# A decoder layer of three blocks: the attention keys' split moved beside the state space, and the last softmax sums inverted in SBUF

## The diff under test

The keys are split in the state space: in each half of a round (4 steps) one piece of 128x256 is loaded, its `hi` is made by ScalarE at the end of step 2 or 6 (behind that step's weight splits), its `lo` by GpSimd at the end of the same step, and both are stored. 32 pieces make the 16 key tiles. For the buffer `kpart` the ring `xs` shrinks from 4 to 3. The attention prepares queries only. The last tile's sums are inverted where they lie, 128x512 in two halves of 128x256, and its scaling, addition and store go by the same halves.

```diff
@@ state_space @@
-        xs = sb("xs", [P, 4, CHUNK], F32)
+        xs = sb("xs", [P, XS, CHUNK], F32)
+        kpart = sb("kpart", [P, 2, E // 2], F32)
...
+                    if s % HPG == 0:
+                        u, at = key_part(g, s)
+                        after(sp, k_st, 32 * u)
+                        sp.dma_start(kpart[:, 0, :], sh.d_ctx[at]).then_inc(k_ld, 16)
+                    if s % HPG == 3:
+                        u, at = key_part(g, s)
+                        sp.wait_ge(klo_ok, u + 1)
+                        for part in range(2):
+                            sp.dma_start(sh.d_k[part][at], kpart[:, 1 - part, :]).then_inc(k_st, 16)
...
-                        if known(first, s, 4):
-                            act.wait_ge(skip_ok, k - 3)
-                        act.activation(xs[:, s % 4, :], cb[:, :], ACT.Tanh).then_inc(tanh_ok, 1)
+                        if known(first, s, XS):
+                            act.wait_ge(skip_ok, k - XS + 1)
+                        act.activation(xs[:, k % XS, :], cb[:, :], ACT.Tanh).then_inc(tanh_ok, 1)
...
                         for kind, t, gg in splits(g, s, last):
                             split(kind, t, gg, first and gg is g)
+                        if s % HPG == 2:
+                            u, _ = key_part(g, s)
+                            act.wait_ge(k_ld, 16 * (u + 1))
+                            act.activation(kpart[:, 1, :].bitcast(F32R), kpart[:, 0, :], ACT.Copy).then_inc(khi_ok, 1)
...
+                    if not tail and s % HPG == 2:
+                        u, _ = key_part(g, s)
+                        pool.wait_ge(khi_ok, u + 1)
+                        a = kpart[:, 0, :]
+                        pool.tensor_tensor(a.bitcast(F32R), a, kpart[:, 1, :], ALU.subtract).then_inc(klo_ok, 1)
@@ cross_attention @@
                     if more:
-                        low(1, *ahead(g, s, 2))
                         invert(*ahead(g, s, 2))
...
-                        if j == 1 and more:
-                            high(1, *ahead(g, s, 2))
...
-                straight(step, NS, ROUNDS, 4)
+                straight(step, NS, ROUNDS, 3)
                 for i in range(2):
-                    sp.wait_ge(o_st[i], 16 * NS * ROUNDS // 2)
+                    c = slice(i * E // 2, (i + 1) * E // 2)
+                    sp.wait_ge(o_ok, LAST + i + 1)
+                    sp.dma_start(sh.d_x2[LAST * P:(LAST + 1) * P, c], o[:, LAST % 2, c]).then_inc(o_st[LAST % 2], 16)
...
+                for i in range(2):
+                    c = slice(i * E // 2, (i + 1) * E // 2)
+                    pool.wait_ge(recip_ok, LAST + i + 1)
+                    pool.tensor_tensor(o[:, p, c], pv[:, p, c], rsum[:, p, c], ALU.mult).then_inc(scaled_ok, 1)
+                    pool.wait_ge(scaled_ok, LAST + i + 1)
+                    pool.tensor_tensor(o[:, p, c], o[:, p, c], sh.acc[:, LAST - HT, c], ALU.add).then_inc(o_ok, 1)
...
+                dve.wait_ge(sum_rd, LAST + 1)
+                dve.wait_ge(scaled_ok, LAST - 1)
+                for i in range(2):
+                    c = slice(i * E // 2, (i + 1) * E // 2)
+                    dve.reciprocal(rsum[:, p, c], ssum[:, p, c]).then_inc(recip_ok, 1)
```

More of the change, by code:

```diff
@@ L659, in state_space @@
     RING = 4
+    XS = 3
     SPLITS = {0: [("w", 4, 0), ("w", 5, 0)], 1: [("w", 6, 0), ("w", 7, 0)], 5: [("o", 0, 0), ("o", 1, 0)],
@@ L727, in state_space @@
         q_rows, q_hi = [raw[:, i, :] for i in range(2)], [raw[:, 2 + i, :] for i in range(2)]
-        k_rows, k_hi = [csl[:, i, :] for i in range(2)], [csl[:, 2 + i, :] for i in range(2)]
-        q_ld, k_ld = [sem(f"q_rows_loaded{i}") for i in range(2)], [sem(f"k_rows_loaded{i}") for i in range(2)]
+        q_ld, k_ld = [sem(f"q_rows_loaded{i}") for i in range(2)], sem("k_rows_loaded")
         xstat_ok, xvare_ok, xrstd_ok = sem("q_stats_done"), sem("q_variance_ready"), sem("q_rstd_ready")
         xn_ok, qhi_ok, qlo_ok = sem("q_normalised"), sem("q_hi_ready"), sem("q_lo_ready")
-        khi_ok, klo_ok, part_st = sem("k_hi_ready"), sem("k_lo_ready"), sem("parts_stored")
+        khi_ok, klo_ok, part_st, k_st = sem("k_hi_ready"), sem("k_lo_ready"), sem("parts_stored"), sem("k_parts_stored")
         woutv = sh.d_woutT.rearrange("p e -> (p e)")
@@ L756, in slot_of, with key_part @@
             return nth(kind, t, 0) % RING
+        def key_part(g, s):
+            u = 2 * g + s // HPG
+            return u, (slice(u // 2 * P, (u // 2 + 1) * P), slice(u % 2 * E // 2, (u % 2 + 1) * E // 2))
         def splits(g, s, last):
@@ L859, in _ @@
                     sp.dma_start(q_rows[i], sh.d_x1[i * P:(i + 1) * P, :]).then_inc(q_ld[i], 16)
-                sp.wait_ge(fall_ok, NFALL * NS * R)
                 for i in range(nx):
[L862 to L868, removed]
+                    sp.wait_ge(qlo_ok, i + 1)
+                    for part, tile in enumerate((q_hi[i], q_rows[i])):
+                        sp.dma_start(sh.d_q[part][i * P:(i + 1) * P, :], tile).then_inc(part_st, 16)
+                sp.wait_ge(k_st, 32 * 2 * R)
+                sp.wait_ge(part_st, 32 * nx)
             @block.tensor
@@ L920, in step @@
                         for i in range(NT):
-                            mm = pe.transpose(b_turn[:, i * P:(i + 1) * P], xs[:, s1 % 4, i * P:(i + 1) * P],
+                            mm = pe.transpose(b_turn[:, i * P:(i + 1) * P], xs[:, (k - 1) % XS, i * P:(i + 1) * P],
                                               sh.ident[:, :])
@@ L1030, in step @@
                             split(kind, t, gg, first and gg is g)
+                        if s % HPG == 2:
+                            u, _ = key_part(g, s)
+                            act.wait_ge(k_ld, 16 * (u + 1))
+                            act.activation(kpart[:, 1, :].bitcast(F32R), kpart[:, 0, :], ACT.Copy).then_inc(khi_ok, 1)
                 straight(step, NS, R, 3)
-                for i in range(nx):
-                    act.wait_ge(k_ld[i], 16)
-                    act.activation(k_hi[i].bitcast(F32R), k_rows[i], ACT.Copy).then_inc(khi_ok, 1)
                 for i in range(nx):
@@ L1078, in step @@
                             pool.tensor_tensor(sqsum[:, :], sqsum[:, :], sq[:, :], ALU.add).then_inc(sum_ok, 1)
+                    if not tail and s % HPG == 2:
[3 more added lines that the diff above has]
+                        pool.tensor_tensor(a.bitcast(F32R), a, kpart[:, 1, :], ALU.subtract).then_inc(klo_ok, 1)
                 straight(step, NS, R, 3)
-                for i in range(nx):
-                    pool.wait_ge(khi_ok, i + 1)
-                    pool.tensor_tensor(k_rows[i].bitcast(F32R), k_rows[i], k_hi[i], ALU.subtract).then_inc(klo_ok, 1)
                 if nx:
@@ L1130, in step @@
                         dve.wait_ge(tanh_ok, k + 1)
-                        dve.scalar_tensor_tensor(out=xs[:, s % 4, :], in0=xs[:, s % 4, :], scalar=1.0,
+                        dve.scalar_tensor_tensor(out=xs[:, k % XS, :], in0=xs[:, k % XS, :], scalar=1.0,
                                                  in1=cb[:, :], op0=ALU.add, op1=ALU.mult).then_inc(xs_ok, 1)
@@ L1153, in step @@
                             dve.wait_ge(sum_ok, k - 3)
-                        dve.scalar_tensor_tensor(out=hf[:, s2 % 2, :], in0=xs[:, s2 % 4, :],
+                        dve.scalar_tensor_tensor(out=hf[:, s2 % 2, :], in0=xs[:, (k - 2) % XS, :],
                                                  scalar=sh.dskip[:, bass.ds(j2, 1)], in1=b_y[:, :],
@@ L1210, in cross_attention @@
     HALF_M = NM // 2
+    LAST = NS * ROUNDS - 1
     NF = HH * E // P
@@ L1220, in cross_attention @@
         sem = lambda name: sh.sem(n + name)
-        rows = [sb("rows_q", [P, 2, E], F32), sb("rows_k", [P, 2, E], F32)]
-        hi = [sb("q_hi", [P, 2, E], F32R), sb("k_hi", [P, 2, E], F32R)]
-        lo = [sb("q_lo", [P, 2, E], F32R), sb("k_lo", [P, 2, E], F32R)]
+        rows = sb("rows", [P, 2, E], F32)
+        hi = sb("q_hi", [P, 2, E], F32R)
+        lo = sb("q_lo", [P, 2, E], F32R)
         stats = sb("stats", [P, 2, 6], F32)
@@ L1249, in cross_attention @@
         mrow_set, ones_set = sem("max_rows_cleared"), sem("stack_ones_set")
-        rows_ld = [[sem(f"{w}_rows_loaded{i}") for i in range(2)] for w in "qk"]
+        rows_ld = [sem(f"rows_loaded{i}") for i in range(2)]
         stat_ok, vare_ok, rstd_ok = sem("stats_done"), sem("variance_ready"), sem("rstd_ready")
         xn_ok, entered = sem("rows_normalised"), sem("dve_statistics_entered")
-        hi_ok, lo_ok = [sem("q_hi_ready"), sem("k_hi_ready")], [sem("q_lo_ready"), sem("k_lo_ready")]
-        part_st = [[sem(f"{w}_parts_stored{i}") for i in range(2)] for w in "qk"]
+        hi_ok, lo_ok = sem("q_hi_ready"), sem("q_lo_ready")
+        part_st = [sem(f"q_parts_stored{i}") for i in range(2)]
         stack_ld = [[sem(f"{w}_stack_loaded{i}") for i in range(NS)] for w in "qk"]
@@ L1269, in cross_attention @@
         NPART = 5
-        src = [sh.d_x1, sh.d_ctx]
```

(77 more changed lines are left out.)

## The computation

```python
def _L0_xattn_ref(q, k, v):
    h = 8
    qh = q.reshape(b * h, d // h, m)
    kh = k.reshape(b * h, d // h, -1)
    vh = v.reshape(b * h, c // h, -1)
    qk = jnp.einsum('bdm,bdn->bmn', qh, kh) * scale
    sm = jax.nn.softmax(qk, axis=-1)
    ret = jnp.einsum('bmn,bcn->bcm', sm, vh)
    return ret.reshape(b, c, m)
...
x = x + _L0_attn_ref(_layernorm(x, axis=-1), ...)          # the state space
x = x + _L0_xattn_ref(_layernorm(x, axis=-1), ctx_2048, ctx_2048)
x = x + _L0_ffn_ref(_layernorm(x, axis=-1), ...)           # the experts
```

## Baseline

| what | value |
|---|---|
| time, median of 3 (lowest, highest) | 2171.69 us (2169.29, 2172.12) |
| profiled execution: its time, its span | 2172.05 us, 2170.3 us |
| busy over the span: PE, DVE, ACT, POOL | 94%, 68%, 58%, 41% |
| PE busy in 1100 to 1600 us (state space) | 495.60 of 500 us, granted clock 1.00 |
| PE busy in 1800 to 1850 us (attention) | 49.90 of 50 us, granted clock 1.00 |
| PE busy in 1950 to 2000 us (attention's end) | 32.41 of 50 us, granted clock 0.86 |
| ACT L983, 128x128 (mean of one) | 390 ns |
| ACT L1027, 128x768 (mean of one) | 847 ns |
| ACT L995, 128x512 (mean of one) | 776 ns |

### Its profile

How to read it: one execution, slowest core, us unless ns; L and a number is a source line. 1 busy time by engine, 2 the same in 40 slices (tenths; PEclk the granted TensorE clock), 3 DMA queues, 4 the chain that set the end, 5 groups by cost and what they waited for, 6 DMA issues and landing times. The chain is left out here.

```text
span 2170.3 us, 28737 instructions
## 1 busy us (share of the span) xinstructions
PE 2029.4 (94%) x9864; PEld 1545.8 (71%) x9864; DVE 1465.9 (68%) x2205; ACT 1258.8 (58%) x2499; POOL 886.8 (41%) x691
## 2 busy tenths in 40 slices
PE   5898978999999999999999999999996899995898
PEld 4676867888888888888888888888884333331677
DVE  5787866777766776777776776777674777761653
ACT  3455547566666665665665765765661577774432
POOL 1233333453553543543553543644543123321542
PEclk9999999999999999999999999999998799998899
DMA  4142224131232221235421223221214768853433
GB/s 159 51 151 76 85 96 150 54 83 55 58 101 88 60 77 56 63 127 160 122 73 44 74 81 91 81 66 46 84 44 119 207 188 226 221 158 93 147 94 101
DMA packets 197839, 222.97 MB, mean 103 GB/s; under 512 B 17984, under 2 KB 124608, under 8 KB 197440
## 3 DMA queue, kind: packets, MB, share of 16 engines
q1 hardware_dynamic: 197264, 220.36, 34.5%
q10 hardware_dynamic: 432, 0.79, 0.2%
HBM read 176.53 MB, written 44.56 MB: 102 GB/s over the span
## 5 line engine op out<-in xcount | busy, mean ns | idle before, releaser
L1114 DVE SCALAR_TENSOR_TENSOR s_cb<-b_hs,convp,s_cb 128x510 f32<-128x510 f32 (+2 forms) x384 | 286.8, 747 | 328.0 <-ACT s_cb L995 317.8
L1064 POOL TENSOR_TENSOR s_h_lo<-s_hf,s_h_hi 128x512 fp32r<-128x512 f32 x128 | 170.1, 1329 | 399.0 <-ACT s_h_hi L1004 398.8
L995 ACT ACTIVATE s_cb<-b_hs,convp 128x512 f32<-128x512 f32 x128 | 99.3, 776 | 327.0 <-PE b_hs L173 319.3
L1622 DVE TENSOR_REDUCE x_mx<-x_b_s 128x1 f32<-128x512 f32 x256 | 168.3, 685 | 86.6 <-PE x_b_s L1453 86.2
L983 ACT ACTIVATE s_lm<-s_csl,cs 128x128 f32<-128x128 f32 x512 | 199.8, 390 | 0.0
L1557 ACT ACTIVATE x_pt<-x_b_t 128x512 f32<-128x512 f32 x256 | 148.6, 597 | 75.4 <-PE x_b_t L1466 71.7
L1049 POOL TENSOR_TENSOR s_w_lo<-s_raw,s_w_hi 128x512 fp32r<-128x512 f32 x64 | 98.9, 1565 | 144.5 <-ACT s_w_hi L964 144.5
L897 PE MATMUL s_b_out<-s_o_hi,s_h_hi 128*128 128x512 f32 x504 | 149.5, 419 | 6.8 <-DVE acc L1102 6.8
L940 PE MATMUL s_b_y<-s_lm,s_xt 128*128 128x256 f32 x512 | 152.3, 379 | 0.0
L1453 PEld LDWEIGHTS x_b_s<-x_stack_k,x_stack_q 96*128 96x128 f32 x256 | 51.3, 201 | 136.2 <-DVE x_mx L1622 103.8
L1453 PE MATMUL x_b_s<-x_stack_k,x_stack_q 96*128 96x512 f32 x256 | 123.6, 491 | 24.8 <-DMA x_stack_k<-key_hi 13.8
(11 more groups left out here) (250 smaller groups left out, 5085.1 us busy)
## 6 DMA issues: line engine op xcount, KB each, us to landing
s_csl<-decay_rows SPq DMA_DIRECT2D x128, 256.0 KB, 3.7
s_raw<-in_winT SPq DMA_DIRECT2D x124, 256.0 KB, 4.2
s_raw<-in_woutT SPq DMA_DIRECT2D x64, 256.0 KB, 4.2
cbt_rows<-b_cbt SPq DMA_DIRECT2D x16, 768.0 KB, 4.1
s_cbt<-cbt_rows SPq DMA_DIRECT2D x32, 384.0 KB, 5.1
b_raw<-in_winT SPq DMA_DIRECT2D x36, 256.0 KB, 4.9
x_stack_q<-query_hi SPq DMA_DIRECT2D x32, 256.0 KB, 5.9
m_raw<-in_gu SPq DMA_DIRECT2D x32, 256.0 KB, 3.1
```

The costliest lines, as they stand in the source:

```text
L1064: pool.tensor_tensor(h_lo[:, s2 // HPG, s2 % HPG, :], hf[:, s2 % 2, :], h_hi[:, s2 // HPG, s2 % HPG, :].bitcast(F32), ALU.subtract).then_i ...
L1114: dve.scalar_tensor_tensor(out=o, in0=two(b_hs[s % 2][:, :])[:, :, 0:S - d], scalar=sh.convp[:, bass.ds(j, 1), CTAPS - 1 - d], in1=o, op0= ...
L1622: dve.tensor_reduce(mx[:, j, i:i + 1], b_s[m % 2][:, :], AX_X, ALU.max).then_inc(max_ok, 1)
```

## Measured

The kernel needs nearly the same time, 0.17% more.

The changed kernel takes 2174.70 us, the kernel before 2171.36 us (medians of 20 runs each). The ratio is 1.0017, 95% interval 1.0011 to 1.0024: slower by 0.17%, 3.3 us by the medians and 3.7 by the ratio. The profiled execution of the changed kernel has a span of 2175.2 us, 4.9 us more than before.

A forecast was written before the change was run, and what follows sets the result against it. The prediction took never-idle TensorE to bound the attention's middle and the ScalarE-VectorE chain TensorE waits for to bound state-space rounds. 2171.7 - 5.6 (end) + 5.6 (state space) - 0.4 (start) = 2171.3 us, between 2165 and 2178.

The forecast's parts named there:

- The key work that leaves the middle of the attention: Where attention tiles follow one another: TensorE is never idle, so key work leaving ScalarE, GpSimd and DMA gives back next to nothing.
- The end of the attention: Last attention tile: two reciprocals (3.8 us) and GpSimd halves (1.3 us), last store issued near 1989.3, 5.6 us sooner.
- The start of the attention: Start of the attention: it loses two transfers, perhaps 0.4 us gained.
- The key pieces at the end of step 2: State space, step 2: the pieces placed there meet slack and cost nothing.
- The state space: End of step 6: ScalarE's added operation, about 0.37 us, lengthens TensorE's wait by as much in 15 rounds, 5.6 us lost.
- The strongest way to the other side: State space: a shifted chain with more GpSimd work beside VectorE's product loses 0.4 us more a round, 2177 us; slower 0.28.
- The sum: Whole kernel: 2171.7 - 5.6 + 5.6 - 0.4 = 2171.3 us, no change; within 0.2% given 0.43.

## Afterwards

### Why the prediction was wrong, and which step failed

The forecast was no change, 0.4 us faster; the kernel became 3.3 us slower (2174.70 against 2171.36 us).

**Main cause of the measured outcome.** The last softmax sums inverted in SBUF save 6.4 us (the stretch from their copy to the experts' first load fell from 14.91 to 8.52 us). Against this, the state space loses 11.8 us. It runs in rounds of 8 steps, and once a round TensorE waits for VectorE to add a tile of the output projection to `acc`. The added 0.40 us ScalarE copy of 128x256 at the end of step 6 delays VectorE's chain so that its product `xs` (128x512, both inputs in SBUF) begins behind GpSimd's subtraction `h_lo` (128x512) instead of ahead of it, and takes 1.82 us instead of 0.69. TensorE's wait grows from 0.41 to 1.25 us in 14 rounds. With this copy alone moved to the end of step 4, where ScalarE idles 3.98 us, the kernel takes 2158.05 us instead of 2174.7 us, and the wait is gone.

**The key work that leaves the middle of the attention gives nothing back: held.** There TensorE is busy 49.9 of 50 us, and a tile takes 17.6 us in both traces.

**The end of the attention, 5.6 us forecast: right in mechanism, a little low.** The two reciprocals of 128x256 were put at 1.9 us each, 3.8 us together, from "about 6 ns an element beyond 0.15 us"; that slope gives 1.69 us, not 1.9, and the trace has 1.7 us each, 3.36 us together. So the slope was right and the sum with it was not. The last store was put at 1989.3, which is 5.8 us ahead of 1995.09 and not 5.6. The kernel before with this part alone takes 2166.35 us, 5.1 us less by the medians (interval of the ratio: 3 to 8 us less).

**The start of the attention, two transfers fewer, 0.4 us forecast: right in direction.** From the first strips' issue to the first matmul pass 9.8 us instead of 10.6, so 0.8 us.

**The key pieces at the end of step 2 cost nothing: held.** A round grew by 0.84 us (82.93 to 83.77 us), which is the growth of the wait at its boundary.

**The state space, 5.6 us forecast: the step that failed.** The place, the end of step 6, and the chain from there through VectorE to the addition were right, but the wait was taken to grow by the time for which the copy holds ScalarE's queue, 0.37 us. ScalarE's chain moved by 0.3 us, and the wait grew by 0.84. (It did so in 14 rounds, not in the 15 of the forecast; at 0.37 us that would be 5.2 us, and it is 11.8.) What came on top is VectorE's `xs` product, 0.69 us before and 1.82 us after, because the shift took it from 0.27 us ahead of GpSimd's `h_lo` to 0.02 us behind it; 0.55 us came back on a later VectorE product (`hf` times `sg`, 1.41 to 0.86 us). 0.30 + 1.13 - 0.55 is 0.88 us, the growth at this boundary (0.38 to 1.25 us is 0.87). The 0.55 us comes from GpSimd's added subtraction of 128x256, which stands there in place of a longer split: without that subtraction the same product takes 1.54 us, and TensorE waits 1.95 us. That the order and not the delay decides is shown by the kernel with the copy cut to 128 columns: in one and the same trace VectorE 0.07 us ahead takes 0.69 us and TensorE does not wait, VectorE 0.07 us behind takes 1.77 us and TensorE waits 1.28 us. That kernel takes 2165.53 us.

The Trainium skill states this in "SBUF — State Buffer", section "SBUF: two separate sides": a VectorE operation with two SBUF inputs and a GpSimd operation that reads SBUF contend for one pair of ports, and whichever starts first has it for the whole instruction. The traces agree: the first of the two keeps its own time (VectorE 0.69 us, GpSimd 1.30 us), and the other is longer (GpSimd 1.78 us, VectorE 1.77 us). An estimate from these rows: one that begins 0.07 us behind, waits for the end of the other and then takes its own time would need 1.30 + 0.69 - 0.07 = 1.92 us either way; both measured times are 0.15 us below that.

**The strongest way to the other side: partly right.** It was named as VectorE's 128x768 product beside more GpSimd work, at 0.4 us a round and 2177 us. A collision of that size (0.5 us beyond the delay) is there, but on another product: the one of 128x768 takes 2.04 us before and after, and `xs` grew. The blame on added GpSimd work was wrong: with GpSimd's subtraction taken out the kernel takes 2200.06 us, 25 us more, and the wait grows to 1.95 us a round. The small operation keeps the 128x512 weight splits off VectorE's products; without it they begin first, and behind some of these longer waits TensorE ran at 1.2 GHz for a while.

**The sum.** -6.4 (end) + 11.8 (rounds) - 0.8 (start) is +4.6 us; the medians differ by 3.3 us, the two profiled spans by 4.9. The sum forecast, -0.4 us, missed by one term, the rounds, with 0.8 us too little at the end and 0.4 at the start to soften it. One thing more differs between the two traces: whether TensorE's clock falls behind a wait. TensorE waits 1.67 us at the start of the attention's third, fourth and fifth tile in both kernels. In both the clock fell to 1.2 GHz for a while behind the wait at the fourth (0.79 on the mean over 8 us). In the changed one it fell behind the wait at the fifth too, and in the kernel before it did not; the changed one lost 1.5 us there. The view by stretch of the kernel before (from, to and length in us, busy us of PE, PEld, DVE, ACT and POOL, the granted clock, then DMA share and GB/s):

```profile
1746.00:1755.00 9.00, 7.33 (x48) 2.61 (x40) 7.73 (x16) 4.92 (x10) 1.76 (x2) 1.00 0.68 171
```

The same stretch of the changed kernel:

```profile
1754.70:1763.70 9.00, 7.33 (x38) 2.70 (x31) 6.23 (x12) 3.22 (x6) 0.00 (x0) 0.81 0.66 175
```

In the state space's tail it was the other way round: the kernel before ran the first four matmuls of a projection there in 2.05 us, the changed one in 1.17 us. From the sums of one tile to those of the next pass 20.9 us where the clock fell and 19.4 where it did not, and of the attention's first two such stretches one is long in the kernel before, two in the changed one, none in the kernel with the new end alone and none in the one with the copy in step 4. With one trace of each it is not shown whether the change has a part in this. Two differences stay open: the 1.3 us between the sum and the medians, and the 2.6 us between the 11.0 us that rounds and start show in the traces and the 8.4 us by which the changed kernel is slower than the one with the new end alone.

### What to carry to other kernels

A small operation put on a queue that is behind costs more than its own length when the chain that it shifts passes another engine's work on VectorE's and GpSimd's common port: read which of the two starts first and by how much, in several rounds. Here the margin was 0.27 us in most rounds and 0.12 to 0.14 us in others, and a 0.3 us shift spent it. Put such work where the queue idles before its next input (here 3.98 us at the end of step 4), and check each place in the round, as a mean over the stage does not show the one place that is tight. And a short GpSimd operation between two long ones can be worth having: with the copy out of the way, the 128x768 product beside it took 1.49 us instead of 2.04, and the last 0.4 us of TensorE's wait went away.

### What the runs showed of the hardware that I had not expected

Leaving 32 GpSimd operations of 128x256 out made the kernel 25 us slower. A difference of 0.14 us in the start of one VectorE operation (0.07 us ahead or behind) was worth 1.28 us of TensorE's time. In the kernel without GpSimd's subtraction TensorE's clock fell in 7 of 14 rounds behind a wait of 1.9 to 2.1 us, and in the other 7 it did not behind waits as long: where it fell, groups of four matmuls took 1.79 and 1.91 us in place of 1.18 and 1.08, and the round lost 1.6 us.
